# Putting the last expert's rows to their tokens by one-hot products on TensorE instead of through DRAM

### What does this kernel compute?

```python
x = x + attention(layernorm(x), ctx_1024, ctx_1024, Wq, bq, Wk, bk, Wv, bv)   # 8 x 128 tokens, 8 x 120 keys
xt = layernorm(x).reshape(-1, 128)                     # 1024 tokens
scores = xt @ gate_w.T                                 # 8 experts
top_vals, top_idx = top_k(scores, 2)
combine = einsum('tke,tk->te', one_hot(top_idx, 8), softmax(top_vals))
h = silu(einsum('td,ehd->eth', xt, w1)) * einsum('td,ehd->eth', xt, w3)       # hidden 512
ye = einsum('eth,edh->etd', h, w2)
x = x + einsum('te,etd->td', combine, ye)
```

### Which lines change?

The last expert's output is made with tokens as rows: `down` multiplies 96 columns of `hT` by `w2`, three products a chunk in place of one. ScalarE and VectorE weight these rows as they take them out of PSUM. VectorE has built three one-hot matrices `home[k]` (96 rows x 1024 tokens) during experts 5 to 7, and TensorE multiplies them with the weighted rows into two banks, which VectorE adds to `x1`. So the last expert isn't scattered. Since its part rows are then never written, all of `parts` that is read is cleared by one DMA of 1 MB early on. The overflow loop moves to the last expert, between its second and third hidden chunk; its copy to `ov_xT` goes from ScalarE to VectorE, and products on ones are put between its steps. A row carries one more number (the token's place), so `DR` is D + 3. GpSimd makes two more iotas, a memset and two copies. The tables for the overflow loop are made up to one expert earlier.

```diff
@@ -42,7 +42,10 @@
-    DR = D + 2
...
+    DR = D + 3
...
+    LAST = E - 1
     expert_rows = nc.dram_tensor("expert_rows", [AHEAD + E * REG, DR], F32, kind="Internal").ap()
@@ -88,6 +91,9 @@
         warm = sb("warm", [P, 1])
+        place = sb("place", [P, B], I32)
+        all_places = sb("all_places", [L, B, P], I32)
+        zeros = sb("zeros", [P, D])
@@ -161,6 +167,9 @@
+        home = [w1_sb[0:L, 2 * TOK:3 * TOK], w1_sb[0:L, 3 * TOK:4 * TOK], w3_sb[0:L, 2 * TOK:3 * TOK]]
@@ -179,7 +188,8 @@
         ps_xT, ps_a, ps_b, ps_y, ps_yr = bank[0], [bank[1], bank[2]], [bank[4], bank[5]], [bank[3], bank[6]], bank[7]
-        ps_ovxT, ps_ova, ps_ovb, ps_ovy = (b[:, 0:P] for b in (ps_xT, ps_a[0], ps_b[0], ps_y[0]))
+        ps_ovxT, ps_ova, ps_ovb, ps_ovy = (b[:, 0:P] for b in (ps_xT, ps_a[0], ps_b[0], ps_y[1]))
+        ps_last, ps_home = [ps_y[0], ps_xT, ps_y[1]], [ps_yr, ps_a[0]]
@@ -215,6 +225,8 @@
         s_part = [sem(f"s_part{q}") for q in range(B // 2)]
+        s_cleared, s_home, s_last, s_even, s_odd, s_homed, s_own = (
+            sem(n) for n in ("s_cleared", "s_home", "s_last", "s_even", "s_odd", "s_homed", "s_own"))
         s_half, s_sum = sem("s_half"), sem("s_sum")
@@ -279,6 +291,10 @@
+            sp.wait_ge(s_empty, 4)
+            sp.dma_start(parts[0:K2 * TOK, :].rearrange("(s r) d -> s r d", s=S),
+                         zeros[:, :].unsqueeze(1).broadcast_to([P, K2 * B, D])).then_inc(s_cleared, 16)
             for t in range(B):
@@ -312,6 +328,7 @@
                            channel_multiplier=KT).then_inc(s_empty, 1)
+            nc.gpsimd.memset(zeros[:, :], 0.0).then_inc(s_empty, 1)
@@ -327,14 +344,17 @@
                                      (col_row[:, :, :], [[1, KT], [KT, L]], 0, 0),
+                                     (place[:, :], [[1, B]], 0, B), (all_places[:, :, :], [[1, B], [B, P]], 0, 0),
                                      (tok[:, 0, :, D].bitcast(I32), [[K2, B]], 0, K2 * B),
...
                 nc.gpsimd.iota(t, pattern=pattern, base=b, channel_multiplier=m).then_inc(s_const, 1)
-            pool.wait_ge(s_const, 12)
+            pool.wait_ge(s_const, 14)
             nc.gpsimd.tensor_scalar(region[:, :], iota_e[:, :], REG / P, AHEAD / P, ALU.mult,
...
             nc.gpsimd.tensor_copy(spare[:, :], spare_id[:, :]).then_inc(s_const, 1)
+            for c in range(K2):
+                nc.gpsimd.tensor_copy(tok[:, c, :, D + 2], place[:, :]).then_inc(s_const, 1)
             pool.wait_ge(s_bv, 16)
@@ -354,7 +374,8 @@
-            for e in range(E):
+            pool.wait_ge(s_cleared, 16)
+            for e in range(LAST):
                 for k in range(KT):
@@ -372,7 +393,7 @@
             for p in range(NY):
-                pool.wait_ge(s_out[p], 16 * KT * E // NY)
+                pool.wait_ge(s_out[p], 16 * KT * len(range(p, LAST, NY)))
             pool.sem_inc(s_landed, 1)
@@ -506,6 +527,12 @@
+            def overflow_hidden():
+                n = overflow_steps(act)
+                with act.Fori(0, n) as i:
+                    act.wait_ge(s_ova, i + 1)
+                    nc.scalar.activation(ov_sil, ps_ova, ACT.Silu).then_inc(s_ovsil, 1)
@@ -516,22 +543,20 @@
                         copy_rows(e - 1)
+                    if c == 1 and e == LAST:
+                        overflow_hidden()
                     if c == 2 and e + 1 < E and e + 1 >= KP:
...
                         copy_xgT(e + 1)
-                    if e == KP and c > 0:
-                        weigh_raw(c - 1)
-            copy_yT(E - 1)
-            n = overflow_steps(act)
-            copy_rows(E - 1)
...
-            with act.Fori(0, n) as i:
-                act.wait_ge(s_ovt, i + 1)
-                nc.scalar.activation(ov_xT, ps_ovxT, ACT.Copy).then_inc(s_ovxT, 1)
-                act.wait_ge(s_ova, i + 1)
-                nc.scalar.activation(ov_sil, ps_ova, ACT.Silu).then_inc(s_ovsil, 1)
+                    if e == KP and c < KP:
+                        weigh_raw(c)
...
+            act.wait_ge(s_out[LAST % NY], 16 * KT)
+            for k in range(0, KT, 2):
+                act.wait_ge(s_last, k + 1)
+                nc.scalar.activation(y_sb[LAST % NY][0:L, k * D:(k + 1) * D], ps_last[k][0:L, 0:D], ACT.Copy,
+                                     scale=xg[:, LAST, k, D + 1:D + 2]).then_inc(s_even, 1)
@@ -681,7 +706,7 @@
             normalise(1, 1, x1, tok[:, 0], s_x2n)
-            dve.wait_ge(s_const, 13)
+            dve.wait_ge(s_const, 15)
             top_two(0)
@@ -734,7 +759,7 @@
             def overflow_lanes():
-                dve.wait_ge(s_const, 15)
+                dve.wait_ge(s_const, 17)
                 dve_.tensor_scalar(ov_mask[:, :, :], each(ov_lack), minus_lane[:, 0:1], -1.0, ALU.is_lt, ALU.mult)
@@ -764,9 +789,39 @@
+            def homes(k):
...
+                if k == 0:
+                    dve.wait_ge(s_xg[LAST], 16)
+                dve_.tensor_scalar(home[k], all_places[:, :, :].rearrange("p b s -> p (b s)"),
+                                   xg[:, LAST, k, D + 2:D + 3], None, ALU.is_equal).then_inc(s_home, 1)
...
+            def overflow_rows():
+                n = overflow_steps(dve)
+                dve.wait_ge(s_ovzero, 1)
+                with dve.Fori(0, n) as i:
...
+                    dve.wait_ge(s_ovload, 64 * i + 64)
+                    dve_.tensor_tensor(ov_xc.bitcast(I32), ov_x.bitcast(I32), ov_masks[:, bass.ds(i, 1)].broadcast_to([P, DR]),
+                                       ALU.bitwise_and).then_inc(s_ovclean, 1)
+                    dve.wait_ge(s_ovclean, i + 1)
+                    dve_.tensor_tensor(ov_id[:, :], ov_xc[:, D:D + 1].bitcast(I32), ov_spares[:, bass.ds(i, 1)], ALU.add)
...
+                    dve_.tensor_scalar(ov_prev[:, :], ov_y[:, :], ov_keeps[:, bass.ds(i, 1)], None, ALU.mult)
+                    dve.wait_ge(s_ovt, i + 1)
+                    dve_.tensor_copy(ov_xT, ps_ovxT).then_inc(s_ovxT, 1)
+                    dve.wait_ge(s_ovb, i + 1)
+                    dve.wait_ge(s_ovsil, i + 1)
+                    dve_.tensor_tensor(ov_hT, ps_ovb, ov_sil, ALU.mult).then_inc(s_ovh, 1)
+                    dve.wait_ge(s_ovd, i + 1)
+                    dve_.scalar_tensor_tensor(out=ov_y[:, :], in0=ps_ovy, scalar=ov_xc[:, D + 1:D + 2], in1=ov_prev[:, :],
+                                              op0=ALU.mult, op1=ALU.add).then_inc(s_ovy, 1)
...
                 for c in range(HC):
+                    if e == LAST and c == 1:
+                        overflow_rows()
                     hidden(HC * e + c)
@@ -789,41 +844,36 @@
                         overflow_passed()
+                        overflow_sums()
                     if e == 4 and c == 3:
-                        overflow_sums()
+                        overflow_lack()
+                        overflow_lanes()
                     if e == 5 and c == 2:
-                        overflow_lack()
+                        overflow_weights()
                     if e == 5 and c == 3:
-                        overflow_lanes()
+                        homes(0)
                     if e == 6 and c == 2:
-                        overflow_weights()
+                        dve_.memset(ov_y[:, :], 0.0).then_inc(s_ovzero, 1)
                     if e == 6 and c == 3:
-                        dve_.memset(ov_y[:, :], 0.0).then_inc(s_ovzero, 1)
...
-            n = overflow_steps(dve)
-            dve.wait_ge(s_ovzero, 1)
-            with dve.Fori(0, n) as i:
...
-                dve.wait_ge(s_ovload, 64 * i + 64)
-                dve_.tensor_tensor(ov_xc.bitcast(I32), ov_x.bitcast(I32), ov_masks[:, bass.ds(i, 1)].broadcast_to([P, DR]),
-                                   ALU.bitwise_and).then_inc(s_ovclean, 1)
-                dve.wait_ge(s_ovclean, i + 1)
-                dve_.tensor_tensor(ov_id[:, :], ov_xc[:, D:D + 1].bitcast(I32), ov_spares[:, bass.ds(i, 1)], ALU.add)
...
-                dve_.tensor_scalar(ov_prev[:, :], ov_y[:, :], ov_keeps[:, bass.ds(i, 1)], None, ALU.mult)
-                dve.wait_ge(s_ovb, i + 1)
-                dve.wait_ge(s_ovsil, i + 1)
-                dve_.tensor_tensor(ov_hT, ps_ovb, ov_sil, ALU.mult).then_inc(s_ovh, 1)
-                dve.wait_ge(s_ovd, i + 1)
-                dve_.scalar_tensor_tensor(out=ov_y[:, :], in0=ps_ovy, scalar=ov_xc[:, D + 1:D + 2], in1=ov_prev[:, :],
-                                          op0=ALU.mult, op1=ALU.add).then_inc(s_ovy, 1)
...
+                        homes(1)
+                    if e == 7 and c == 0:
+                        homes(2)
...
+            dve.wait_ge(s_last, 2)
+            dve.wait_ge(s_out[LAST % NY], 16 * KT)
+            dve_.tensor_scalar(y_sb[LAST % NY][0:L, D:2 * D], ps_last[1][0:L, 0:D], xg[:, LAST, 1, D + 1:D + 2], None,
+                               ALU.mult).then_inc(s_odd, 1)
+            for g in range(G):
+                dve.wait_ge(s_homed, g + 1)
+                dve_.tensor_tensor(grp(x1, g), grp(x1, g), ps_home[g][:, :].rearrange("p (t d) -> p t d", t=TG),
```

(63 more changed lines are left out.)

### What does the profiler show before the change?

How to read it: one execution, slowest core, us unless ns; L and a number is a source line. 1 busy time by engine, 2 the same in 40 slices (tenths; PEclk the granted TensorE clock), 3 DMA queues, 4 the chain that set the end, 5 groups by cost and what they waited for, 6 DMA issues and landing times.

```text
span 130.2 us, 1695 instructions
## 1 busy us (share of the span) xinstructions
PE 90.3 (69%) x495; PEld 70.2 (54%) x495; DVE 65.3 (50%) x230; ACT 50.1 (38%) x131; POOL 50.3 (39%) x70
## 2 busy tenths in 40 slices
PE   6989978398967509299899996600699999840000
PEld 2345964373766408189798985300689888620000
DVE  4772589777956332269276571301547662410063
ACT  4035778488931010234163771310336555240000
POOL 7387003405787775000000277772006281655000
PEclk9999999855699995959999999975569999995555
DMA  3969999930111112380000011111000012211474
GB/s 102 229 262 420 430 393 353 377 136 20 41 61 41 61 46 66 102 259 8 0 0 3 0 35 45 45 30 30 0 0 21 25 30 60 71 33 50 97 263 122
DMA packets 7593, 14.23 MB, mean 109 GB/s; under 512 B 1168, under 2 KB 5520, under 8 KB 6816
## 3 DMA queue, kind: packets, MB, share of 16 engines
q1 hardware_dynamic: 5440, 11.02, 24.5%
q0 software_dynamic: 1312, 2.31, 5.8%
q10 hardware_dynamic: 832, 0.79, 1.8%
HBM read 10.08 MB, written 4.03 MB: 108 GB/s over the span
## 4 chain that ended last, share of the span: by engine, by line
PE 47%; another core or an unknown queue 17%; DVE 16%; DMA 7%; issue 4%; ACT 4%; POOL 3%; POOLq 0%; ACTq 0%; DVEq 0%
PE bank L1010 11%; PE bank L987 7%; PE bank L989 7%; PE bank L988 6%; DMA w_sb<-parts 3%; PE bank L1020 2%; DMA x_sb<-in_x 2%; DVE onehot L652 2%; DVE stats L551 2%; PE bank L879 2%; DMA parts<-ov_y,ov_id 2%; PE bank L898 2%; POOL parts L360 1%; PE bank L839 1%
## 5 line engine op out<-in xcount | busy, mean ns | idle before, releaser
L987 PE MATMUL bank<-xgT,w_hi 128*128 128x288 f32 x64 | 24.7, 387 | 13.9 <-DVE xgT L756 11.8
L764 DVE TENSOR_TENSOR kT<-bank,xn 128x288 f32<-128x288 f32 x24 | 11.0, 458 | 30.3 <-issue 10.9
L360 POOL DMA_INDIRECT parts<-qT,xg x12 | 11.1, 922 | 38.1 <-ACT qT L492 35.7
L478 ACT ACTIVATE xn<-bank 128x288 f32<-128x288 f32 x32 | 13.1, 408 | 27.8 <-remote 15.3
L987 PEld LDWEIGHTS bank<-xgT,w_hi 128*128 128x128 f32 x64 | 13.0, 203 | 17.8 <-DVE xgT L756 12.7
L989 PE MATMUL bank<-xgT,w_hi 128*128 128x288 f32 x64 | 19.7, 308 | 0.0
L988 PE MATMUL bank<-xgT,w_lo 128*128 128x288 f32 x64 | 19.6, 307 | 0.0
L353 POOL DMA_INDIRECT expert_rows<-tok,slot x16 | 15.8, 989 | 9.8 <-DVE slot L638 5.2
L1010 PE MATMUL bank<-kT,w_sb 128*128 128x288 f32 x48 | 16.4, 428 | 0.0
L360 POOL DMA_INDIRECT parts<-x_sb,xg x12 | 11.0, 918 | 6.9 <-ACT x_sb L492 3.8
L988 PEld LDWEIGHTS bank<-xgT,w_lo 128*128 128x128 f32 x64 | 13.1, 204 | 0.7
(11 more groups left out here) (147 smaller groups left out, 146.1 us busy)
## 6 DMA issues: line engine op xcount, KB each, us to landing
w_sb<-in_w1T SPq DMA_DIRECT2D x2, 1024.0 KB, 10.1
w_sb<-in_w3T SPq DMA_DIRECT2D x2, 1024.0 KB, 13.3
w_sb<-in_w2T SPq DMA_DIRECT2D x2, 1024.0 KB, 18.0
expert_rows<-xg SPq DMA_DIRECT2D x1, 1170.0 KB, 17.1
xg<-expert_rows SPq DMA_DIRECT2D x8, 146.2 KB, 3.1
x_sb<-in_x SPq DMA_DIRECT2D x2, 256.0 KB, 3.2
w_sb<-parts SPq DMA_DIRECT2D x2, 256.0 KB, 4.1
w_sb<-parts ACTq DMA_DIRECT2D x2, 256.0 KB, 4.4
```

The costliest lines, as they stand in the source:

```text
L360: nc.gpsimd.indirect_dma_start(parts[:, :], bass.IndirectOffsetOnAxis(ap=xg[:, e, k, D:D + 1].bitcast(U32), axis=0), y_sb[e % NY][0:L, k * ...
L478: nc.scalar.activation(sil[j % 2], ps_a[j % 2][:, 0:CAP], ACT.Silu).then_inc(s_sil, 1)
L764: dve_.tensor_tensor(hT[j % HC], ps_b[j % 2][:, 0:CAP], sil[j % 2], ALU.mult).then_inc(s_hid, 1)
L987: mm(ps[:, 0:CAP], w_hi[k][:, at], xT[:, 1, :], start=True, stop=False)
```

### How long did it take before?

| | us |
|---|---|
| median of 3 runs | 132.33 |
| lowest, highest | 130.85, 133.17 |
| the profiled execution: its own time | 132.1 |
| its span in the trace | 130.2 |

### What was predicted before the run?

It took one serial chain at the end as the bound, 11.8 us from last product to first add; the new terms on TensorE's path sum to 11.9, so time stays about the same: 132.0 us, range 128.8 to 135.8.

### Did it help?

| | before | after |
|---|---|---|
| median of 10 runs, us | 132.66 | 126.66 |
| lowest, highest, us | 130.85, 133.66 | 124.25, 127.51 |
| profiled execution, us | 132.1 | 124.52 |
| its span, us | 130.2 | 122.8 |

Executions of either kernel scatter by about 3 us, in a fast and a slow group, and a ratio compares the fast ones alone, so that it can differ from the ratio of the medians. The two traces lie 7.4 us apart where the medians lie 6.0: they show where the time went, and medians and ratios how much it is.

What follows compares the result with a forecast made beforehand.

Steps and rivals of the forecast that it cites:

- the clearing of the parts, the longer rows and the extra iotas: Ahead of the end: these fall where the queues and GpSimd have slack; no time was given for them.
- The sum for the end: From the old end of down to the adds of the parts: 4.2 + 0.7 + 0.5 + 5.8 + 0.7 = 11.9 us, against 11.8 before.
- its first term: Overflow body before the third hidden chunk delays TensorE 3.5 to 4.5 us, up to 0.5 more for one-hot builds; summed as 4.2.
- delay by the overflow body ahead of the third chunk: On TensorE's path: body takes 4.4 us on VectorE after 0.8 of issue, partly overlapping queued products; summed as 4.2 us.
- nine products of the last `down` in place of three wide ones: Last expert's down on TensorE: nine products take 2.2 us where three wide ones took 1.47, +0.7.
- 24 one-hot products: TensorE's products at the end, before the adds of the parts: 5.8 us.
- weighting ahead of them: Weighting the last expert's rows before the one-hot products: about 0.5 us.
- the build of one one-hot matrix of 1024 columns: Three builds ahead of the overflow body, about 1.1 us each by scaling 0.32 us for 288; up to 0.5 more delay.
- last add to `x1`: At the end, after the one-hot products: about 0.7 us.
- The danger named: TensorE's clock falls during the overflow body, one-hot products run at half speed: about 4 us more, some 136 us.

### Why was the prediction wrong, and where it was right?

The prediction gave 132.0 us, no change, range 128.8 to 135.8; the kernel took 126.66 us against 132.66, ratio 0.945.

**The main cause of the gain** is that ScalarE weights the rows of experts 0, 1 and 2 one hidden chunk earlier in expert 3, which moves GpSimd's back-to-back scatters to `parts`. With this one edit undone, the changed kernel took 132.9 us against 132.1 for the old one (ratio 1.019), and all of the gain was lost. It isn't enough by itself: with this edit alone, the old kernel took 128.75 against 132.06 us (ratio 0.983), a third to a half of the gain. While GpSimd issues a long run of scatters, one each 1.22 us, ScalarE and VectorE go on with waits of 2 to nearly 10 us although their inputs are there, mostly until 0.7 to 2.8 us after its last one. In the old kernel the run has twelve scatters, ends at 88.6 us, and expert 5's input (the transposed rows that its products read) is made at 91.8; in the new one it has nine, ends at 83.6, and that input is made at 87.1, 4.7 us sooner. After it TensorE works at half clock until 96.6 us in the old kernel and at the full clock in the new one, where the next two experts take 2.3 us less. Together that is 7.0 of the 7.4 us between the two traces.

**That the scatters hold the others up** is shown by moving them. Held until experts 3 and 4 were through, they let these run in 5.8 and 5.7 us, with no long wait, and then held up the next experts until 101.9 us, 1.1 after their end; that kernel took 135.1 us. With the last three of the twelve held until expert 5's input was made, ScalarE went on at 86.5, 0.7 us after the ninth, and that input came at 88.8; that kernel took 128.66 us against 132.03, an interval of 0.952 to 1.005 that just takes in no change, so that this run rests on its trace. A break of only 1.35 us after the ninth brought nothing: the input came at 91.5.

**The step that failed** is that everything ahead of the end was put at nothing. The prediction added up the end alone, and said of the rest only that the clearing of the parts, the longer rows and the extra iotas fall where the queues and GpSimd have slack. The earlier weighting, which stands in the diff as two lines, isn't in it at all, though the edits ahead of the end brought 4.1 us of the 6.0 by the medians (127.83 us against 131.88 with the old end). It took the stage of expert 4 as given, though a wait of 7.8 us stood there on TensorE and two slices of the page were idle. The idle time was seen and not asked for its cause.

**The sum for the end** was near as a whole: it forecast 11.9 us from the old end of the last product to the first add against 11.8, so no gain, and measured is 0.5 less, from expert 6's output to the first add, 15.8 for 16.3. That it came so near is in part luck: its first term was 1.1 us too high, and waits that it hadn't made up for about half of that. Its terms:

| term | forecast us | measured us |
|---|---|---|
| delay by the overflow body ahead of the third chunk | 4.2 | 3.1 (TensorE's next `up` starts 3.4 us after the turned-out rows start, 0.3 before) |
| nine products of the last `down` in place of three wide ones | 0.7 (2.2 for 1.5) | 0.9 (2.4 for 1.5), and a wait of 0.4 for VectorE between them |
| 24 one-hot products | 5.8 | 5.6 |
| weighting ahead of them | 0.5 | 0.2 on the chain; the rest beside the last products |
| the build of one one-hot matrix of 1024 columns (the forecast gave three of them up to 0.5 within the first term) | 1.1 | 0.74 |
| last add to `x1` | 0.7 | 0.6 |

The danger named, that TensorE's clock falls in the overflow body, did not come: the granted clock is 1.00 from 90 to 120 us. The change puts products on ones between the steps of that body, and no run left them out.

**What stays open.** All edits ahead of the last expert with the old end took 127.83 us, 1.2 more than the full change by the medians, and the two ratios (0.972 and 0.945) lie further apart. The traces give the new end 0.5 to 0.7 us, and lay 2.6 of the 3.3 us between these two kernels ahead of expert 6's output, where the run of scatters had twelve in the one and nine in the other. Why it has nine in one execution and twelve in another isn't shown beyond the times at which expert 3's rows are ready, and no run has the new end alone with the scatters kept apart. Nor is it shown by what path the scatters hold the others up. The rival was that engines wait while their code is loaded. The Trainium skill, Advanced Engine Details and Errata, ISA Cache, says that an engine's instructions are cached in lines of 16 KB, 256 instructions each. The page of the profile before agrees in size, four packets of the instruction queue 8 with 0.07 MB. But the DMA view of the kernel before, from 78 to 92 us, has no packet of an instruction queue, only the scatters' own, and the kernel with all scatters held has none from 81 to 105 us, where its waits stand:

```profile
DMA packets 320, 0.49 MB, mean 35 GB/s; under 512 B 160, under 2 KB 160, under 8 KB 320
## 3 DMA queue, kind: packets, MB, share of 16 engines
q0 software_dynamic: 320, 0.49, 12.3%
```

At 12.3% the DMA engines aren't full either.

### What carries over to other kernels?

Before a diff's headline is priced, go through its small edits, and ask of each what it starts earlier and on which engine; without the two lines that moved ScalarE's weighting the rest of the change gained nothing. An idle stretch on the path with `remote` or `issue` as releaser and inputs long there is worth an experiment of its own: hold back the engine that is busy meanwhile and see whether the wait goes with it. Be wary of long runs of GpSimd's indirect DMAs: groups of three, with 1.6 to 2.6 us between them, passed in experts 5 to 7 of the new kernel without such waits, and runs of nine and more did not, nor did three that followed nine after 1.35 us. That a kernel with short groups throughout is faster was not tried.

### What did the hardware show that was not expected?

- Runs of GpSimd's indirect DMAs hold up ScalarE, VectorE and with them TensorE, beginning some 3 to 6 us into a run of part scatters and ending 0.7 to 2.8 us after it (read so in eight of ten traces: run ends 83.3 to 100.8, the next ScalarE instruction 84.3 to 101.9; in the one of all edits ahead of the last expert, ScalarE went on at 86.9, 1.1 before the run's end, and in the one with the break of 1.35 us, 0.2 after the ninth scatter). The 16 token scatters from 30.5 to 50.9 us stand beside such waits in both kernels, of 7.4 and 8.1 us on ScalarE; no run moved these. GpSimd itself kept a pace of 1.22 us, but for single scatters that took up to 0.5 us more. The Trainium skill, DMA: Bandwidth & Descriptors, SWDGE vs HWDGE vs iDMA, tells of the other direction, that VectorE in its two-port mode locks GpSimd out of the memory with its descriptor rings; no run here shows that.
- A comparison of 1024 int32 columns on VectorE took 0.74 us and one of 288 columns 0.38 (the latter written as fp32r and not f32), so scaling by columns alone overshoots.
- In the kernel before TensorE's last product ended at 84.5 us, its granted clock was 1.00 until 86, 0.59 from 86 to 88 and 0.50 from then on. It resumed at 92.3 and had the full clock again by 96.7, where its products follow each other every 0.13 us in place of 0.24.
